# Edge tables by TensorE transposes, and a clear shared with VectorE, in a graph network kernel

## What was changed

The 48 products that turn the tables become `transpose` instructions with the same operands; the two row vectors are still turned by products. `CLEAR` is 6715 of the 12640 columns of the half k = 1: VectorE clears these, as its second instruction, and ScalarE the other 5925.

```diff
+    CLEAR = AGG * 17 // 32
...
-            act.activation(aggT[:, 1, :], zeros[:, 0, 0:1].to_broadcast([P, AGG]), ACT.Copy).then_inc(s_aggclear, 1)
+            act.activation(aggT[:, 1, CLEAR:], zeros[:, 0, 0:1].to_broadcast([P, AGG - CLEAR]), ACT.Copy)\
+               .then_inc(s_aggclear, 1)
...
             tc.then(v.memset(epsc[:, :], EPS))
+            v.memset(aggT[:, 1, 0:CLEAR], 0.0).then_inc(s_aggclear, 1)
...
-            dve.wait_ge(s_aggclear, 2)
+            dve.wait_ge(s_aggclear, 3)
...
                 for t in range(T):
                     at = (n % 2) * 512 + t * P
-                    last = mm(pB[:, at:at + cnt], rowtable[0:cnt, c, t * P:(t + 1) * P],
-                              flip[0:cnt, P - cnt:P], start=True, stop=True)
+                    last = nc.tensor.transpose(pB[:, at:at + cnt], rowtable[0:cnt, c, t * P:(t + 1) * P],
+                                               flip[0:cnt, P - cnt:P])
                 last.then_inc(s_tT, 1)
```

More of the change, by code:

```diff
@@ L226, in bass_gnn_then_routed_ffn @@
         HTx = work[:, 0:2 * HID].rearrange("p (b k n) -> p b k n", b=2, k=KH)
-        assert max(o3 + QB * PAY, o4 + 2 * LB * NT) <= KC * AGG and 6 * RW + 8 * GCH <= KC * AGG
+        assert KC == 2 and max(o3 + QB * PAY, o4 + 2 * LB * NT) <= KC * AGG and 6 * RW + 8 * GCH <= KC * AGG
         assert 8 * GCH * P <= 16 * C and 7 * NB * NX + 16 * NB <= SLOTS * T * C
```

## The program it belongs to

```python
def _gcn_layer(x, W, b, edge_weight, edge_src, edge_dst):
    support = x @ W
    msgs = support[edge_src] * edge_weight[:, None]
    agg = jax.ops.segment_sum(msgs, edge_dst, num_segments=N_NODES)
    return agg + b
...
h = jax.nn.elu(_gcn_layer(x, W1, b1, edge_weight, edge_src, edge_dst))
h = jax.nn.elu(_gcn_layer(h, W2, b2, edge_weight, edge_src, edge_dst))
...
x = x + gnn(layernorm(x))      # x: 12500 x 256, 200000 edges sorted by dst
x = x + ffn(layernorm(x))      # 8 experts, hidden 1024, each row by the expert of its largest gate
```

## Where the time went without the edit

| what | value |
|---|---|
| time, median of 3 runs | 4603.02 us (4600.81 to 4608.95) |
| the profiled execution's own time | 4603.17 us |
| its span | 4601.4 us |
| busy: TensorE, VectorE, ScalarE, GpSimd | 76%, 44%, 27%, 72% |
| chain that ended last | GpSimd 57%, issue 22%, TensorE 10%, VectorE 6% |
| source table landed, VectorE's first cast starts | 8.13 us |
| fourth source table copied; group vectors ready | 18.1 us; 24.15 us |
| first group vector turned; first gather | 27.67 us; 29.31 us |
| first S built, the loops start | 47.44 us |

### Its profile

One profiled execution on the slowest core, in us unless ns is written; L12 is line 12 of the kernel. 1 busy time (PEld: TensorE's weight loads), 2 busy tenths in 40 slices (PEclk: granted clock), 3 DMA queues, 4 the chain that ended last, 5 costly groups with the idle time before them and its releaser, 6 DMA issues.

```text
span 4601.4 us, 85184 instructions
## 1 busy us (share of the span) xinstructions
PE 3503.2 (76%) x21451; PEld 3293.4 (72%) x21452; DVE 2046.0 (44%) x7189; ACT 1224.6 (27%) x2040; POOL 3291.7 (72%) x3470
## 2 busy tenths in 40 slices
PE   4556767677666777668888888878878888769998
PEld 4555666666666666658787878878878787758887
DVE  6766433333333333334545454544444454453333
ACT  5554111000000000004433333333333333241111
POOL 6766777777777777767777777777777777616665
PEclk7667776666666666658888898888898888889999
DMA  5554443333333333334444444444444444345554
GB/s 162 180 175 127 119 119 115 113 111 113 112 113 113 112 112 113 112 95 129 149 144 143 146 147 145 142 147 144 143 145 146 145 143 146 120 140 178 177 177 149
DMA packets 248436, 628.04 MB, mean 136 GB/s; under 512 B 66407, under 2 KB 113142, under 8 KB 247742
## 3 DMA queue, kind: packets, MB, share of 16 engines
q0 software_dynamic: 174048, 492.93, 37.0%
q1 hardware_dynamic: 69646, 103.75, 6.3%
q10 hardware_dynamic: 4176, 26.61, 1.6%
HBM read 520.27 MB, written 103.73 MB: 136 GB/s over the span
## 4 chain that ended last, share of the span: by engine, by line
POOL 57%; issue 22%; PE 10%; DVE 6%; DMA 2%; POOLq 1%; ACT 1%; DVEq 1%; ACTq 0%; SPq 0%
POOL rows L538 54%; PE pA L1457 4%; PE pA L1316 3%; DVE LG L969 2%; DVE S L909 1%; POOL aggT L572 1%; POOL gates L577 1%; DMA rows<-h_scratch,idx 1%; DMA rows<-xn_scratch,idx 1%; PE pB L1357 1%; DVE LG L989 1%; POOL out_dram L582 1%; POOLq L358 1%; PE pC L1339 1%; PE pC L1447 0%
## 5 line engine op out<-in xcount | busy, mean ns | idle before, releaser
L1316 PE MATMUL pA<-S,rows 128*128 128x96 f32 x12544 | 2100.7, 341 | 1000.6 <-DMA rows<-xn_scratch,idx 399.2
L1316 PEld LDWEIGHTS pA<-S,rows 128*128 128x128 f32 x12544 | 1995.4, 252 | 1113.6 <-issue 388.4
L538 POOL DMA_INDIRECT rows<-h_scratch,idx x1568 | 1492.9, 952 | 495.1 <-issue 488.1
L538 POOL DMA_INDIRECT rows<-xn_scratch,idx x1296 | 1228.4, 948 | 397.7 <-issue 391.0
L909 DVE TENSOR_SCALAR S<-iota_p,tdst,twgt 128x96 f32<-128x96 f32 x3168 | 866.5, 349 | 1.5 <-issue 1.2
L960 DVE TENSOR_TENSOR aggT<-aggT,pA 128x192 f32 x784 | 274.9, 351 | 1052.8 <-PE pA L1316 869.0
L1009 DVE TENSOR_TENSOR zb<-pZ,brow 128x256 f32<-128x256 f32 x198 | 84.1, 425 | 850.4 <-issue 563.5
L1357 PE MATMUL pB<-work,w 128*128 128x128 f32 x3232 | 385.6, 278 | 0.0
L628 ACT ACTIVATE stage<-aggT 128x256 f32 x196 | 81.7, 417 | 1133.5 <-DVE aggT L960 1042.5
L1457 PE MATMUL pA<-aggT,work 128*128 x1680 | 382.3, 381 | 0.0
L1357 PEld LDWEIGHTS pB<-work,w 128*128 128x128 f32 x3232 | 369.0, 192 | 0.0
(11 more groups left out here) (188 smaller groups left out, 2556.6 us busy)
## 6 DMA issues: line engine op xcount, KB each, us to landing
pay_scratch<-work SPq DMA_DIRECT2D x98, 512.0 KB
rows<-h_scratch,idx POOLq DMA_INDIRECT x1568
rows<-xn_scratch,idx POOLq DMA_INDIRECT x1296
work<-in_x_dram ACTq DMA_DIRECT2D x15, 896.0 KB
xn_scratch<-work ACTq DMA_DIRECT2D x14, 896.0 KB, 4.0
h_scratch<-work SPq DMA_DIRECT2D x98, 128.0 KB
pay_scratch<-work SPq DMA_DIRECT2D x98, 128.0 KB
work<-in_x_dram SPq DMA_DIRECT2D x97, 128.0 KB
```

Source lines behind the costliest of these rows:

```text
L538: pool.indirect_dma_start(rows[:, s, t, :], None, source, bass.IndirectOffsetOnAxis(at, 0))\
L1316: last = mm(to[:, k * W:(k + 1) * W], rows[:, slot, t, k * P:(k + 1) * P], Sx[:, t, :], start=(t == 0), stop=(t == T - 1))
```

## A guess before measuring

Gathers on GpSimd were taken to bound most of the kernel. In the setup, VectorE's chain starts at about 22.9 instead of 29.35 us: 6.5 us saved, at most half lost later, giving 4596.5 us, range 4590 to 4603.

## Timing with the edit

About level: a run takes 0.13% less time than it did.

| what | before | after |
|---|---|---|
| time, median of 22 runs each | 4603.7 us | 4597.36 us |
| ratio, 95% interval | | 0.9987 (0.9981 to 0.9993) |
| span of the profiled execution | 4601.4 us | 4597.0 us |
| the twelve tables turned, first group vector | 27.67 us | 20.49 us |
| first gather | 29.31 us | 22.12 us |

What follows compares the result with a forecast made beforehand.

Steps and rivals of the forecast that it cites:

- What the setup saves moves all that follows: Setup, first 47 us before the loops: its saving, 6.5 us, moves what follows, with no more than half lost later.
- The clear alone is worth the 0.6 us that TensorE waited: Setup: ScalarE's shorter clear ends at 7.7 us, removing only TensorE's wait from 13.32 to 13.96 us, worth 0.6 us.
- Half of the matmuls, so 0.9 to 1.0 us per table at half pace, all done near 21 us: Setup, TensorE: four transposes make 0.9 to 1.0 us per table; twelve tables end near 21 us instead of 27.67.
- The group vectors don't bind: Setup, VectorE: group vectors, ready 6.1 us after the fourth copy, come at about 19.5 us, so they don't bind.
- The row sums run at half pace, up to 3 us: Setup, after the tables: row sums, 1.7 us before, run at half pace and take up to 3 us.
- VectorE's clear takes 6 us from 1 us on and is free: Setup start: VectorE's part takes about 6 us from 1 us on, ending before its first cast at 8.13 us: free.
- The slower end, a lower granted clock or a lost phase in the loops: First layer: TensorE's granted clock falls or its loops lose phase, giving 4615 us; slower by over 0.2% has chance 0.1.

## Afterwards

### Why the prediction was right, with one step wrong

The forecast was 4596.5 us within 4590 to 4603; measured were 4597.36 us, 0.13% under the kernel before. The main cause: the setup ends earlier, by 7.2 us in one trace of the changed kernel (the first matrix S, with which the loops start, at 40.24 us against 47.44) and by 6.2 us in another (41.23), and the end follows. The stages behind the first S don't get shorter: together they take 4543.7 us in the one trace before and 4546.5 and 4547.0 us in two after, and kernels of this study that leave these stages alone have up to 4550.2 us.

Two parts make the gain. The transposes need 48 matmuls for the tables where the products need 96. With them alone, ScalarE clearing the whole half as before, the first S came at 43.95 us, 3.49 us earlier than before. With the split clear alone, the tables turned by products, it came at 43.69 us, 3.75 us earlier. What the clear does differs with its company: with products it lets TensorE's pace rise sooner (matmuls of 421 ns become ones of 270 to 290 ns at about 15 us instead of 22); with transposes it removes a wait of 2.21 us, until 13.96 us, for ScalarE's first copy, and the tables are done at 20.49 us instead of 22.93. There it is worth 3.71 us (43.95 to 40.24) or, by the second trace, 2.72 us.

- **What the setup saves moves all that follows: right.** With VectorE's clear done five times the first S came 21.9 us later than in the kernel before, and the time was 24.6 us longer (ratio 1.0056, 1.0041 to 1.0072, or 19 to 33 us); no slack showed. With the transposed tables in four parts of PSUM the first gather came 4.1 us earlier but the first S did not (40.40 us), and the gathers of the first layer began no earlier (389.0 us against 385.9 and 389.3): it is the start of the loops that counts. Between the two traces of the changed kernel, stages of one and the same program differ by up to 2.4 us, and in the first the stages took 2.8 us more than before, which is why it ended only 4.4 us earlier and not 7.2. The medians' 6.3 us are the better number.
- **The clear alone is worth the 0.6 us that TensorE waited: wrong, and this is the step that failed.** It was sized by TensorE's wait for the first copy, 13.32 to 13.96 us. Alone it was worth 3.75 us. The gap cost mostly by keeping TensorE at half pace: matmuls of 425 ns from 15 to 22 us, against 282 ns from 15 to 23 us where TensorE had no gap. Two extra products put into the gap, with ScalarE's full clear left as it was, gave the first S at 43.68 us, the same gain as the split clear, by more work. In the Trainium skill, "TensorE: Matmul & The Clock Gate", section "What's actually happening", the clock is set by how busy the array has been recently; by that rule a gap can cost more than its length, and these traces agree.
- **Half of the matmuls, so 0.9 to 1.0 us per table at half pace, all done near 21 us: right in the sum, in part by luck.** 48 matmuls instead of 96, the 36 of 128 columns at 421 to 434 ns each; four tables took 3.67 us (13.42 to 17.09 us), 0.92 us each; done at 20.49 us. By the weight loads 2.79 of these 3.67 us are work and 0.88 us are idle stretches of 0.23 to 0.33 us between tables. The prediction did not name these, but it priced the work too high, as every fourth table is a short one of 8 groups; the two offset each other. The missed step was hidden too: the transposes never reached full pace in the changed kernel, and the sum had them at half pace throughout, so the clear's effect on pace was not needed. On top of the split clear the transposes are worth 3.45 us (43.69 to 40.24) or, by the second trace of the changed kernel, 2.46 us (to 41.23).
- **The group vectors don't bind: right, by 0.9 us.** They were ready at 19.6 us. When the tables went round four parts of PSUM and were done at 16.2 us, TensorE waited 3.20 us for the vectors and the first S stayed at 40.40 us.
- **The row sums run at half pace, up to 3 us: right or wrong by the run.** These are the products that turn the two row vectors: 1.68 us in the first trace of the changed kernel, 2.69 in the second, 2.83 with the transposes alone. The forecast put 1.9 us between the end of the tables near 21 us and VectorE's start at 22.9, and its setup gain of 6.5 us lies between the two traces: that is luck.
- **VectorE's clear takes 6 us from 1 us on and is free: free, but barely.** It took 7.12 us with the issue time ahead of it, from 0.95 to 8.07 us. In both traces of the changed kernel the source table landed at 8.3 us, so VectorE still waited 0.24 us. With the tables in four parts of PSUM the cast began at 7.99 us with no wait for the table, directly behind the clear; there the clear may have cost about 0.1 us, as in a kernel without it the cast once began at 7.91 us.
- **The slower end, a lower granted clock or a lost phase in the loops: not seen.** The granted clock of the first layer's main stage was 0.66 before and 0.66 and 0.67 after.

Not settled: each setup was traced once or twice, and when TensorE's pace rises differs by some us from trace to trace, so the split into 3.49 and 3.75 us may shift by about 1 us. The times of the two parts alone, 0.9993 (0.9984 to 1.0002) and 0.9998 (0.9989 to 1.0007) of before, are consistent with the traces' 3.5 and 3.75 us but don't show them.

### What to carry to other kernels

A short wait of TensorE in a stretch of work is priced by what its pace does afterwards, not by its length: read the mean of the same matmul on both sides of the gap. In this setup, which runs ahead of loops bound by another engine, every us counted once, so it paid to look at its chain, and after each cut at which engine is next (here the group vectors, 0.9 us away). A difference of 0.1% is better read from the start of a stage in the trace, and its size at the end from many runs, than from two profiled spans.

### What the runs showed that I had not expected

- TensorE's pace in the first 30 us is seen in the durations and not in the granted clock of the record: the view of windows has 1.00 from 0 to 30 us before the change, while the 128-column matmuls in it take 421 ns until about 22 us and 275 ns at 26 us. Sixteen matmuls took 3.76 us there, 235 ns each, against 119 ns each late in the kernel: the lower of the two clock levels (1.2 GHz) held. Later in the record the two agree: with the tables in four parts of PSUM it has 0.50 from 19.4 to 22.4 us, behind TensorE's wait of 3.20 us, and the row products in it take 421 ns.
- Transposes raise the pace as products do: in a stream from 9.35 us on with hardly a gap (four parts of PSUM) their matmuls took 421 to 422 ns at 11 to 12 us and 273 from 13 us on. The Trainium skill, "TensorE: Matmul & The Clock Gate", section "Part 4: PE-mode transpose", says that the full clock does not engage for transposes; here the trace differs, and the measurement decides. Its 275 ns for a bf16 transpose in a kernel's context is near the 273 ns of the fp32 ones here, which are those at full pace.
- With copies in two parts of PSUM and idle stretches of 0.23 to 0.33 us among the tables, the transposes stayed at half pace for all their 10.7 us.
- A memset of 6715 columns took 5.65 us and had 1.47 us of issue ahead of it each time, even directly behind the same memset: 7.12 us in all.
